# Attention units handled in pairs, and SELU's exponent and the rounding of sequences spread over more points, in a fused two-layer kernel

**Profiler page.** One profiled execution on the slowest core, in us unless ns is written; L12 is line 12 of the kernel. 1 busy time (PEld: TensorE's weight loads), 2 busy tenths in 40 slices (PEclk: granted clock), 3 DMA queues, 4 the chain that ended last, 5 costly groups with the idle time before them and its releaser, 6 DMA issues.

```text
span 2207.0 us, 47550 instructions
## 1 busy us (share of the span) xinstructions
PE 1846.3 (84%) x17168; PEld 1485.9 (67%) x17168; DVE 1491.6 (68%) x4963; ACT 890.1 (40%) x2197; POOL 752.9 (34%) x630
## 2 busy tenths in 40 slices
PE   3678999999999999999999999999989877076560
PEld 2576777888788778778887878788866555044330
DVE  4685465778777877787877777777777777253440
ACT  2353544545354535453545454534435441021110
POOL 1000000005051414232332323232515337768885
PEclk9998999999999999999999999999999898587775
DMA  6773844525253433433342324142300000076655
GB/s 215 258 266 108 278 160 159 186 100 156 77 156 115 126 98 123 133 104 107 108 126 83 123 81 143 52 132 94 97 3 9 8 18 13 8 139 116 115 89 74
DMA packets 167560, 251.51 MB, mean 114 GB/s; under 512 B 67361, under 2 KB 122980, under 8 KB 166576
## 3 DMA queue, kind: packets, MB, share of 16 engines
q10 hardware_dynamic: 43656, 153.58, 20.6%
q0 software_dynamic: 56672, 51.14, 10.8%
q1 hardware_dynamic: 67016, 43.91, 7.4%
HBM read 203.03 MB, written 87.40 MB: 132 GB/s over the span
## 4 chain that ended last, share of the span: by engine, by line
PE 61%; DVE 11%; DMA 10%; issue 8%; ACT 5%; POOL 3%; ACTq 1%; SPq 0%; POOLq 0%; DVEq 0%
PE W L1028 28%; PE Cb L1028 21%; PE L L1028 5%; PE W L1201 5%; DMA odd_sum_dram<-qv 5%; DMA out<-qv 3%; POOL slots_dram L944 2%; PE L L1056 1%; DVE area_h L2073 1%; POOL odd_sum_dram L1008 1%; ACT conv_s L1494 1%; DMA ring<-filters_dram 1%; ACT area_h L1519 1%; DVE ring L2123 1%; ACTq L1625 1%
## 5 line engine op out<-in xcount | busy, mean ns | idle before, releaser
L1028 PE MATMUL Cb<-seq_hi,ring 128*128 128x174 f16 x4356 | 572.4, 240 | 20.2 <-DVE seq_lo L1745 10.4
L1028 PE MATMUL Cb<-seq_lo,ring 128*128 128x174 f16 x2178 | 506.2, 240 | 0.0
L944 POOL DMA_INDIRECT slots_dram<-rows,slot_i x384 | 464.3, 1209 | 121.4 <-issue 121.4
L1028 PEld LDWEIGHTS Cb<-seq_hi,ring 128*128 128x128 f16 x4356 | 386.3, 97 | 51.6 <-DVE seq_lo L1745 11.1
L932 POOL TENSOR_TENSOR rstd<-ve,minus_half 115x3 f32<-115x3 f32 x64 | 61.0, 952 | 995.1 <-DVE ve L1811 527.7
L1561 ACT ACTIVATE area_k<-W 115x345 f32<-115x345 f32 x384 | 175.9, 458 | 357.1 <-PE W L1201 355.8
L2073 DVE CUSTOM_DVE_ANT_0 area_h<-W,offsets 115x345 f32<-115x345 f32 x384 | 196.3, 513 | 102.8 <-PE W L1028 96.2
L1028 PE MATMUL W<-area_k,qv 64*115 64x345 f16 (+1 forms) x1920 | 251.9, 379 | 7.2 <-DVE area_h L1982 3.9
L1555 ACT ACTIVATE area_h<-area_h,nmax 115x345 f32<-115x345 f32 x384 | 221.7, 577 | 32.4 <-DVE nmax L2073 32.0
L1028 PEld LDWEIGHTS Cb<-seq_lo,ring 128*128 128x128 f16 x2178 | 212.5, 98 | 14.3 <-issue 0.5
L1201 PE MATMUL W<-ident,area_h 115*115 115x115 f32 x1152 | 194.8, 278 | 26.5 <-DVE nmax L2073 15.8
(11 more groups left out here) (268 smaller groups left out, 2942.2 us busy)
## 6 DMA issues: line engine op xcount, KB each, us to landing
ring<-filters_dram ACTq DMA_DIRECT2D x252, 512.0 KB, 4.0
slots_dram<-in_empty_slots POOLq DMA_DIRECT2D x8, 1544.0 KB, 14.1
area_k<-slots_dram SPq DMA_DIRECT2D x64, 193.0 KB
filters_dram<-ring ACTq DMA_DIRECT2D x24, 512.0 KB, 4.4
band<-band_dram SPq DMA_DIRECT2D x64, 189.0 KB, 2.8
filters_dram<-offsets ACTq DMA_DIRECT2D x12, 512.0 KB, 4.2
slots_dram<-rows,slot_i POOLq DMA_INDIRECT x384
x_win<-in_xpad SPq DMA_DIRECT2D x16, 252.0 KB
```

The costliest lines, as they stand in the source:

```text
L944: pool.indirect_dma_start(out=slots_d, out_offset=bass.IndirectOffsetOnAxis(ap=slot_i[parity(b)][:, m:m + 1], axis=0), in_=rows[parity(b)] ...
L1028: return pe.matmul(o, l, r, start=start, stop=stop)
```

**Starting point.**

| | before |
|---|---|
| median of 3 runs | 2207.47 us (2207.11 to 2209.03) |
| the profiled execution | 2208.81 us |
| its span | 2207.0 us |
| TensorE (PE) busy, share of the span | 1846.3 us, 84% |
| VectorE (DVE) busy | 1491.6 us, 68% |
| ScalarE (ACT) busy | 890.1 us, 40% |
| GpSimd (POOL) busy | 752.9 us, 34% |
| mean granted TensorE clock | 0.932 |
| chain that ended last | PE 61%, DVE 11%, DMA 10%, issue 8%, ACT 5% |

**Reference program.**

```python
h = _L0_tok_ref(x, ...)                       # band softmax over 31 taps, conv to 512 channels (31 taps), SELU, product back to 128
h = h + _L0_attn_ref(_layernorm(h), ...)      # 8 heads of 64, softmax, position scores
h = h + _L0_ffn_ref(_layernorm(h), ...)       # 8 experts of 256, top 2, and a shared one
h = h + _L1_attn_ref(_layernorm(h), ...)      # 8 heads of 16, no softmax
h = h + _L1_ffn_ref(_layernorm(h), ...)       # 64 experts of 64, top 8

def _L0_tok_ref(x, Wl, bl, bias, Wc, bc, W2, b2):
    ...
    z = jax.lax.conv_general_dilated(y, Wc, (1,), 'VALID', dimension_numbers=('NCH', 'OIH', 'NCH'))
    z = z + bc[None, :, None]
    z = jax.nn.selu(z.transpose(0, 2, 1))
    return z @ W2.T + b2

def _L0_attn_ref(x, ...):
    ...
    attn = jax.nn.softmax((content + pos_score) * scale, axis=-1)
    out = jnp.einsum('bhlm,bhmd->bhld', attn, v)
    ...
```

**Modification.** Maxima of both units of a pair are taken in the even step, the second one at the end of the step's work. Both exponents follow in the next even step, and both transposes and copies in the odd step behind that. The estimates from which PSUM banks are assigned and convolution matmuls shared out are changed to match. SELU's exponent becomes an event of its own, one point after the Relus, and VectorE's combining comes one point later. The rounding of sequences is spread over three steps, and their remainders come one step later.

```diff
+def turned(s):
+    return [s - 3, s - 2] if s % 2 and 3 <= s < UNITS + 2 else []
...
 def lone_step(s):
-    return 0.45 * (s < UNITS and s % 2 == 0) + 0.32 * (TURN <= s < UNITS + TURN) + 2.5 * (pair_at(s, TURN + 1) is not None)
+    return 0.45 * (s < UNITS and s % 2 == 0) + 0.32 * len(turned(s)) + 2.5 * (pair_at(s, TURN + 1) is not None)
...
-ACT_EVENTS = {"e": (0, 1), "selu": (4, 2)}
-DVE_EVENTS = {"U": (1, 1), "U1": (2, 1), "z02": (3, 1), "z13": (4, 1), "add": (4, 3)}
+ACT_EVENTS = {"e": (0, 1), "selu": (4, 2), "exp": (4, 3)}
+DVE_EVENTS = {"U": (1, 1), "U1": (2, 1), "z02": (3, 1), "z13": (4, 1), "add": (4, 4)}
...
-LAST_EVENT = max([p.group_at[(OC - 1, 4)] + 3 - HEAD - POINTS - STEP0 for p in (STEADY, SECOND)] + [TAIL_STEP])
+LAST_EVENT = max([p.group_at[(OC - 1, 4)] + 4 - HEAD - POINTS - STEP0 for p in (STEADY, SECOND)] + [TAIL_STEP])
...
-SPLIT_AT = [TAIL_STEP + 1, TAIL_STEP + 2]
+ROUND_AT = {TAIL_STEP: (0, 1), TAIL_STEP + 1: (2,), TAIL_STEP + 2: (3,)}
+SPLIT_AT = [TAIL_STEP + 2, TAIL_STEP + 3]
...
-KEEPS = {"ln": 3, "out0": 2, "q": 3.2, "k": 2, "v": 2, "gate0": 2, "S": 2.5, "T": 3, "hid": 4, "sg": 5, "su": 5,
+KEEPS = {"ln": 3, "out0": 2, "q": 3.2, "k": 2, "v": 2, "gate0": 2, "S": 2, "T": 3, "hid": 4, "sg": 5, "su": 5,
          "N": 4.5, "O": 13, "Y": 5}
...
-        if attends and TURN <= s < UNITS + TURN:
-            out.append((("T", s - TURN), t + 0.7))
+        out += [(("T", u), t + 0.7) for u in turned(s) if attends]
...
-        free[b] = max(free[b], t) + KEEPS[use[0]] + (KEEP_STEP if use[0] == "S" and use[1] % 2 else 0)
+        free[b] = max(free[b], t) + KEEPS[use[0]] + (1.5 if use[0] == "S" and use[1] % 2 else 0)
...
 # TensorE
-                    if ro.a is not None and TURN <= s < UNITS + TURN:
-                        u = s - TURN
+                    for u in turned(s) if ro.a is not None else []:
                         pe.wait_ge(p_ready.h, p_ready.at(ro.a, u + 1))
                         step(ro, ("T", u), lambda w: turn_p(w, u))
...
 # ScalarE
+                elif name == "exp":
+                    act.activation(zn, zn, ACT.Exp, scale=-1.0)\
+                        .then_inc(zexp_ready.h, 1)
                 else:
...
                     act.activation(z, z, ACT.Relu, bias=conv_ba[:, o:o + 1], scale=1 / (CS * ALPHA))
-                    act.activation(zn, zn, ACT.Exp, scale=-1.0)\
-                        .then_inc(zexp_ready.h, 1)
...
-                    if ro.a is not None and 1 <= s <= UNITS:
-                        u = s - 1
+                    for u in (s - 2, s - 1) if ro.a is not None and s % 2 == 0 and 2 <= s <= UNITS else []:
                         (h, j), n = unit(u), u % NP
                         act.wait_ge(nmax_ready.h, nmax_ready.at(ro.a, u + 1))
                         act.activation(Pm[:, n, :], Pm[:, n, :], ACT.Exp, bias=nmax[:, n:n + 1],
                                        scale=-1.0, accum_out=psums[:, h, j:j + 1]).then_inc(p_ready.h, 1)
-                    if ro.a is not None and TURN <= s < UNITS + TURN:
-                        u = s - TURN
+                    for u in turned(s) if ro.a is not None else []:
                         bank = wait_full(act, ro, ("T", u))
...
-                    if ro.parity == 1 and ro.next_pair is not None and s == TAIL_STEP:
-                        seq_round(ro.next_pair)
+                    if ro.parity == 1 and ro.next_pair is not None and s in ROUND_AT:
+                        seq_round(ro.next_pair, ROUND_AT[s])
...
 # VectorE
+            def maximum(ro, u):
+                bank, n = wait_full(dve, ro, ("S", u)), u % NP
+                if u >= NP:
+                    wait_full(dve, ro, ("T", u - NP))
+                dve.tensor_tensor_reduce(Pm[:, n, :], bank[0:A, 0:TOK], offset_of[:, unit(u)[0], :], -SCORE, 3e38,
+                                         ALU.add, ALU.min, nmax[:, n:n + 1]).then_inc(nmax_ready.h, 1)
...
-                    if ro.a is not None and s < UNITS:
-                        bank = wait_full(dve, ro, ("S", s))
...
+                    if ro.a is not None and s < UNITS and s % 2 == 0:
+                        maximum(ro, s)
...
                     if ro.f is not None and s in ro.order.hid:
                         hidden(ro, ro.order.hid[s])
+                    if ro.a is not None and s < UNITS and s % 2 == 0:
+                        maximum(ro, s + 1)
```

More of the change, by code:

```diff
@@ L625, in build @@
         seq_ready = Signal("y_phases_ready")
-        seq_hi_ready = Signal("y_phases_hi_ready")
+        seq_hi_ready = Signal("y_phases_hi_ready", 4)
         y_split = Signal("y_split")
@@ L1449, in tok_band, with seq_round @@
                                    bias=tok_bias[:, 0:1]).then_inc(y_ready.h, 1)
[L1451 to L1457, removed]
+            def seq_round(k, parts):
+                if parts[0] == 0:
+                    act.wait_ge(seq_ready.h, seq_ready.at(k, 1))
+                    if not (isinstance(k, int) and k == 0):
+                        act.wait_ge(conv_done.h, conv_done.at(back(k, 1), CHUNKS))
+                for i in parts:
+                    n, src = seq_of[i]
+                    act.activation(seq_hi[:, n], src, ACT.Copy).then_inc(seq_hi_ready.h, 1)
             def load_filters(k, i):
@@ L1622, in _ @@
             store_filter(3)
-            seq_round(0)
+            seq_round(0, range(4))
             for dst, src in layer_loads:
@@ L1648, in _ @@
             copy_offsets(PAIRS)
-            seq_round(1)
+            seq_round(1, range(4))
             every_batch(act, iteration)
@@ L1740, in phases_split @@
             def phases_split(k, part):
-                if part == 0:
-                    dve.wait_ge(seq_hi_ready.h, seq_hi_ready.at(k, 1))
+                dve.wait_ge(seq_hi_ready.h, seq_hi_ready.at(k, 3 + part))
                 for n, src in seq_of[0:3] if part == 0 else seq_of[3:]:
```

**Forecast.** TensorE was taken to bound the kernel; a little over half of 24.6 us of its waits, some 13 us, would come back: 2207 - 13 = 2194 us, range 2180 to 2209.

**Outcome.** Change in run time: +0.57%.

The changed kernel took 2221.11 us (median, 2217.90 to 2225.67) against 2209.07 us for the kernel before on the same chips (2207.11 to 2212.74): ratio 1.0057, 95% interval 1.0046 to 1.0068. It is slower by about 12 us. The profiled execution took 2223.88 us, its span is 2222.1 us.

What follows compares the result with a forecast made beforehand.

Steps and rivals of the forecast that it cites:

- TensorE sets the pace, and only its idle time can be won: About 400 to 1600 us: TensorE is busy 193.85 and 194.95 of 200 us; winnable idle time is some 35 us.
- ScalarE's burst at SELU delays exponents, and taking the third activation out of it wins time: ScalarE, 889.30 to 891.75 us: three activations delay P's exponents, TensorE waits 1.07 us; the change takes 0.77 us out.
- The waits for maxima come from such bursts too, so about half of them come back: TensorE before transposes of P: few long waits, 12.1 us behind maxima; of 24.6 us in all, some 13 us return.
- Maxima keep nearly their place in VectorE's order: VectorE's order of work: the change leaves maxima nearly where they were; no size given.
- The strongest way to the other side: ScalarE and five PSUM banks work in bursts: 0.1 us at 180 pairs adds 18 against 8 recovered, 2217 us; slower 0.16.
- Nothing is given back in the expert stage: Expert stage behind 1700 us: the change doesn't touch it, so none of the gain is lost there.

**Why the prediction was wrong.**

The prediction was 2194 us, faster by 13 us; the kernel took 2221.11 us, slower by 12. P is the matrix of attention's exponents, which TensorE transposes. The main cause: after the change, transposes of P are put in PSUM banks that a score tile of the step before still holds. VectorE frees such a bank by taking the tile's maximum, and it does so only at the end of its step, behind SELU's combining, which the same change moved into just those steps. TensorE's waits for maxima before transposes went from 13.4 to 47.2 us. The changed kernel with both maxima moved to the start of the step took 2197.89 us; with VectorE's convolution events moved behind the second maximum, 2195.49 us; with only the PSUM banks assigned otherwise, 2208.48 us. The meeting of the two parts is what costs: the pairing without the spreading of SELU and of the rounding took 2209.23 us, no more than the kernel before, the spreading without the pairing 2213.79 us.

- **TensorE sets the pace, and only its idle time can be won.** Right, but for the clock, which came on top (below). The time between two products with W2, one pair of batches apart, went from 212.38 us (781.80 to 994.18 us) to 214.92 us (788.04 to 1002.96 us); TensorE's waits in it went from 7.25 to 9.66 us.
- **ScalarE's burst at SELU delays exponents, and taking the third activation out of it wins time.** The wait is right: it fell from 9.4 to 3.8 us. It was not the end of the chain. With the spreading alone that wait fell to 2.1 us and the kernel was still 0.21% slower, as the same edit put VectorE's combining of 1.4 us one point later, in an even step, ahead of the maximum that frees the bank.
- **The waits for maxima come from such bursts too, so about half of them come back.** This is the step that failed. The row "PE W L1201 <- DVE nmax L2073: 12.1, 12, 1.1" was read as lateness of the data, from maximum to exponent to transpose. But the transposes read what ScalarE writes, so a wait of theirs that ends with a maximum is one for a bank. The kernel before has one such pair, unit 21's transposes behind unit 23's scores, and it accounts for the two waits of 1.07 and 1.06 us per pair of batches. The prediction put the first of them, at 897.62 us, down to SELU's three activations. Rows of the kernel before say otherwise:

```profile
893.71 0.20 ACT L1555 ACTIVATION_READ_ACCUMULATOR area_h<-area_h,nmax 115x1 f32 x1
...
896.95 0.51 DVE L2073 CUSTOM_DVE_ANT_0 area_h<-W,offsets 115x345 f32<-115x345 f32 x1
...
1008.34 0.53 PE L1201 MATMUL W<-ident,area_h 115*115 115x115 f32 x3 [1.06 <-DVE nmax L2073]
```

Unit 21's exponents were done at 893.91 us, 3.7 us before its transposes; what came just ahead of them was the maximum of unit 23. The next batch has the same wait, 1.06 us at 1008.34 us, with none of SELU's operations in the 10 us ahead of it. So taking work out of SELU's burst could not win these waits back. The bank assignment, which the diff changes and which can be worked out from the source, has five such pairs after. The prediction named the banks only in its way to the other side and didn't go through them.
- **Maxima keep nearly their place in VectorE's order.** Literally true, and it misled. The second maximum was behind the preceding step's convolution events before as well. That cost little while one transpose in 24 depended on it; with five it costs up to 2.6 us a time.
- **The strongest way to the other side was put at 2217 us: ScalarE and the five PSUM banks work in bursts, 0.1 us at each of 180 pairs.** That its size came near is luck. The banks were the right place, the mechanism wasn't: it is few long waits (39, up to 2.6 us), not many short ones, and they are VectorE's, not ScalarE's bursts. Paired exponents and copies stay in every variant that ran at 2195 to 2198 us.
- **Nothing is given back in the expert stage.** Nearly right: from the start of the last down product of a shared expert to the end of the span it is 342.9 us before (from 1864.1 us) and 344.1 us after (from 1878.0 us). The rest of the loss lies ahead of it.
- **What the pairing is worth.** The pairing with both maxima at the start of the step, and SELU and the rounding as before, took 2196.12 us, about 11 us less than the kernel before. The size that was forecast for the whole change is there, once the maximum isn't at the end of the step. From 400 to 1600 us the waits that TensorE shows fell only from 35.9 to 31.7 us (the sum of the rows of that stretch), so part of the gain is in stops too short for these rows. That the weight loads' idle time before transposes went from 32.7 us in 85 stops to 11.1 us in 18 fits this, but which stop is worth what isn't shown. Nor is the gain one of the order of work alone: with the changed order and other banks nothing of it was left (2208.48 us), though TensorE's waits in the same stretch, 38.7 us, were near those of the kernel before.
- **What stays open.** The longest stops, 2.5 us, come in another step than the one of 2.13 us. The change also moved the remainders of the sequences one step later, and there three of them (997.03 to 998.37 us) stand ahead of both maxima. With the convolution's events behind the second maximum such a stop is 1.24 us (at 561.59 us); how much of what is left is the remainders isn't shown.

The Trainium skill, page "Perfetto Trace Analysis", section "Optimization Strategy", says that the same gap repeating on the engine that should be saturated can mean that there isn't enough PSUM for the next tile. The trace agrees: the wait comes back with 2.12 or 2.13 us at 687.28, 902.20, 1117.05 and 1332.55 us, 215 us apart. Here it wasn't the number of banks, which stayed at five in all kernels, but which use follows which. The Trainium skill, page "TensorE: Matmul & The Clock Gate", section "Architectural detail: the array is 16× 32×32, not 1× 128×128", calls VectorE's queue strict first in, first out. The trace agrees here as well: the scores of unit 23 were complete while VectorE spent 1.42 us on combining and 1.06 us on the hidden product, and the maximum came after both.

**What to carry to other kernels.**

When TensorE waits for an engine that doesn't write its operands, read the wait as one for a buffer: find which earlier use holds it, and where in that engine's order the releasing instruction stands. When a change touches a table that hands out PSUM banks, list for each use what it follows, ahead of and behind the change, and count those whose predecessor is released late in a step. Put the short instruction that frees a bank for the pacing engine ahead of long ones that nobody waits for yet; here that was worth 23 to 26 us, twice what the change lost.

**What the runs showed of the hardware.**

A stop of TensorE of 1.2 to 2.6 us can cost more than itself. Windows of 2 us of the changed kernel around one of 2.50 us (us of the span, length, busy us and instructions of TensorE's matmuls, its weight loads, VectorE, ScalarE and GpSimd, then the granted clock as a share of 2.4 GHz, DMA share, GB/s):

```profile
1000.00:1002.00 2.00, 0.00 (x0) 0.00 (x0) 1.97 (x5) 0.14 (x1) 0.00 (x0) 1.00 0.00 0
1002.00:1004.00 2.00, 1.85 (x14) 1.78 (x15) 1.14 (x2) 1.29 (x4) 0.00 (x0) 0.86 0.03 8
1004.00:1006.00 2.00, 2.00 (x11) 2.00 (x11) 0.23 (x1) 0.74 (x4) 0.00 (x0) 0.50 0.00 0
1006.00:1008.00 2.00, 2.00 (x16) 2.00 (x16) 0.56 (x1) 0.00 (x0) 0.00 (x0) 0.79 0.00 0
```

The product with W2 that runs in them, in the kernel before and then in the changed one:

```profile
994.18 5.47 PE L1028 MATMUL Cb<-w2T,selu 128*115 128x128 f32 x48 [0.55 <-DVE selu L1756]
```

```profile
1002.96 7.07 PE L1033 MATMUL Cb<-w2T,selu 128*115 128x128 f32 x48
```

TensorE did nothing until 1002.15 us, and after that the granted clock fell to 0.50, which is 1.2 of 2.4 GHz; the same 48 matmuls took 7.07 instead of 5.47 us. Adding up, from 400 to 1600 us in windows of 4 us, 4 us times what the granted clock lacks of 1 (windows under 0.99) gives 12.0 us in the changed kernel, in seven places, each behind a stop of 2.1 to 2.6 us; 1.7 us in one place in the kernel before, and 1.7 us with the convolution's events behind the second maximum. So up to 10 us of the changed kernel's time, against either, is clock, by this estimate. With the fall of waits by 16.6 us in that stretch (52.3 to 35.7) it comes to 26.9 us, of the 29.7 us between the two profiled executions (2223.88 and 2194.16 us). Against the kernel before the same sum comes to 26.7 us (waits 35.9 to 52.3 us), more than the 15.1 us between the profiled executions. The 11.6 us between them are near the 11 us that the pairing with both maxima first brought, but no run shows that they are the same.

Shorter stops can be followed by it too. In the kernel before the clock fell to 0.50 after a stop of 1.47 us that ended at 564.01 us and one of 0.41 us that ended at 565.42 us, and with the convolution's events behind the second maximum after one of 1.24 us that ended at 561.59 us and one of 0.37 us that ended at 562.94 us. The pairing alone lost 8.4 us in the same sum, in four places, after stops of 1.72 to 2.00 us that ended with ScalarE's exponents; with the banks changed alone nothing was lost. But the stops of 2.12 and 2.13 us at 687.28 and 902.20 us were not followed by a lower clock, those of 2.13 and 2.12 us at 470.82 and 1541.47 us were; what tells them apart isn't shown by these runs.
